# Linear attention with routed experts: SyncE's loads behind the scaled input's load, and GpSimd's scatters at the two ends of its step

## The edit

In SyncE's program of a step, the loads of x_in, ctxT and x_res stood first, ahead of the row blocks and of x_T, which waits for the second query product of the step. They now stand behind x_T, each for a group one step further back in the pipeline, that is, one step ahead of before. The row blocks come first. In GpSimd's program, the scatters to the output move from behind the product of z to the head of the step, ahead of the normalisation of `merge` (`scale2`) and of the scaling of x_T; `scale2` now stands before that scaling. The scatters into the buckets move to the end of the step, and wait for the end of the early sums (`s_o`) as long as there are groups to load.

```diff
@@ SyncE, step
-                if load and group_no(load) >= 2:
-                    sp.wait_ge(s_st1, n(load, 4, -4))
-                    load_rows(load)
-                if norm and group_no(norm) >= AHEAD:
-                    sp.wait_ge(s_v, n(norm, 2, -2))
-                    load_context(norm)
-                if attend:
-                    if group_no(attend) >= 2:
-                        added = held(sp, n(attend, 2, -2))
-                        sp.wait_ge(s_const, POOL_MADE)
-                        sp.wait_ge(s_x1, added)
-                    sp.dma_start(x_res[:, slot(attend), :, :], of_x(attend)).then_inc(s_xr[slot(attend)], 16)
                 for quad in (extra_slots_of(j), slots_of(j)):
                     load_slots(quad)
                 if load and group_no(load) >= 1:
                     sp.wait_ge(s_q, n(load, 2))
                     sp.dma_start(x_T[:, :, :], of_xT(load)).then_inc(s_xT, 16)
+                if load and 1 <= group_no(load) < NG - 1:
+                    upcoming = ((j + 1) // 2, (j + 1) % 2)
+                    sp.wait_ge(s_st1, n(upcoming, 4, -4))
+                    load_rows(upcoming)
+                if load and group_no(load) >= AHEAD:
+                    sp.wait_ge(s_v, n(load, 2, -2))
+                    load_context(load)
+                if project:
+                    if group_no(project) >= 2:
+                        added = held(sp, n(project, 2, -2))
+                        sp.wait_ge(s_const, POOL_MADE)
+                        sp.wait_ge(s_x1, added)
+                    sp.dma_start(x_res[:, slot(project), :, :], of_x(project)).then_inc(s_xr[slot(project)], 16)
@@ GpSimd, step
+                for quad in (extra_slots_of(j - 1), slots_of(j - 1)):
+                    scatter(quad)
+                if merge and j < STEPS - 2:
+                    scale2(merge)
                 if norm:
                     pool.wait_ge(s_xT, 16 * n(norm, k=1))
                     pool.wait_ge(s_scale, 16 * n(norm, k=1))
                     pool.tensor_tensor(x_T[:, :, :], x_T[:, :, :],
                                        scale[:, :].rearrange("p (o n) -> p o n", o=1).to_broadcast((P, KC, N)),
                                        ALU.mult).then_inc(s_xs, 1)
-                if merge and j < STEPS - 2:
-                    scale2(merge)
-                if not attend:
-                    for quad in (extra_slots_of(j - 1), slots_of(j - 1)):
-                        scatter(quad)
                 if attend:
                     pool.wait_ge(s_zinv, n(attend, k=1))
                     pool.tensor_tensor(z[:, :], z[:, :], u[:, :], ALU.mult).then_inc(s_zprod, 1)
-                    for quad in (extra_slots_of(j - 1), slots_of(j - 1)):
-                        scatter(quad)
...
-                if route and j < STEPS - 1:
-                    scatter_rows(route)
                 if load:
...
+                if route and j < STEPS - 1:
+                    if load:
+                        pool.wait_ge(s_o, n(attend, k=1))
+                    scatter_rows(route)
```

## The program it belongs to

```python
def attention(queries, keys, values):              # queries: layernorm(x); keys, values: ctx
    q = (queries @ Wq + bq).reshape(N, L, H, -1)
    k = (keys @ Wk + bk).reshape(N, L, H, -1)
    v = (values @ Wv + bv).reshape(N, L, H, -1)
    qp, kp = elu(q) + 1.0, elu(k) + 1.0
    # sums over t' <= t of kp[t'] v[t']^T, applied to qp[t]
    res = scan(...)
    Z = cumsum(qp, axis=1)
    return (res / Z).reshape(N, L, -1) @ Wo + bo

x = x + attention(layernorm(x), ctx, ctx)
h = relu(layernorm(x) @ W1 + b1)
sel = argmax(softmax(h @ W2 + b2))                 # one expert of 8 for each token
x = x + layernorm(x) @ expert_W[sel] + expert_b[sel]
```

## The kernel as it stood

| | before |
|---|---|
| median of 3 runs | 1240.89 us (1233.5 to 1241.03) |
| profiled execution | 1237.12 us, its span 1235.4 us |
| granted TensorE clock, mean | 0.954 |
| PE busy | 1086.7 us (88%), 15724 products |
| PE weight loads busy | 754.2 us (61%) |
| DVE busy | 882.8 us (71%) |
| ACT busy | 374.7 us (30%) |
| POOL busy | 661.3 us (54%) |
| DMA | 152.52 MB, mean 123 GB/s |

### Profiler output for the unedited kernel

How to read it: one execution, slowest core, us unless ns; L and a number is a source line. 1 busy time by engine, 2 the same in 40 slices (tenths; PEclk the granted TensorE clock), 3 DMA queues, 4 the chain that set the end, 5 groups by cost and what they waited for, 6 DMA issues and landing times.

```text
span 1235.4 us, 37612 instructions
## 1 busy us (share of the span) xinstructions
PE 1086.7 (88%) x15724; PEld 754.2 (61%) x15724; DVE 882.8 (71%) x1910; ACT 374.7 (30%) x581; POOL 661.3 (54%) x576
## 2 busy tenths in 40 slices
PE   5689999999999998999999999999989999987573
PEld 3356666666666666566666666666656666665462
DVE  4588888877777776876867687686768768684442
ACT  2223333433233323233332332333232333321220
POOL 3325555556645556655545665455566555354644
PEclk9889999999999999999999999999999999997887
DMA  5564344445445334444434444443344444231441
GB/s 162 149 185 113 113 113 123 121 130 145 128 134 137 88 118 135 130 138 138 122 85 135 136 131 136 139 125 88 126 138 130 134 143 108 57 123 36 147 148 50
DMA packets 90920, 152.52 MB, mean 123 GB/s; under 512 B 19325, under 2 KB 57856, under 8 KB 90624
## 3 DMA queue, kind: packets, MB, share of 16 engines
q1 hardware_dynamic: 67184, 107.03, 30.8%
q0 software_dynamic: 12672, 33.84, 7.6%
q10 hardware_dynamic: 10896, 9.25, 3.5%
HBM read 98.20 MB, written 36.13 MB: 109 GB/s over the span
## 4 chain that ended last, share of the span: by engine, by line
PE 56%; DVE 15%; issue 10%; another core or an unknown queue 8%; POOL 3%; ACT 3%; DMA 3%; SPq 1%; DVEq 0%; POOLq 0%
PE b_a L981 19%; PE b_s L1084 8%; PE b_b L986 8%; PE b_b L1031 5%; PE b_b L1041 5%; DVE stage L688 4%; PE b_s L1008 3%; DVE st L846 2%; PE b_s L1049 2%; PE b_s L1069 2%; DVE rows L797 2%; ACT x2n L607 2%; PE b_s L1021 2%; ACT x2T L613 1%
## 5 line engine op out<-in xcount | busy, mean ns | idle before, releaser
L688 DVE TENSOR_TENSOR stage<-b_s,causal 128x1024 f32<-128x1024 f32 x192 | 226.0, 1218 | 95.3 <-remote 77.6
L477 POOL DMA_INDIRECT buckets<-row,place x128 | 180.0, 1406 | 34.7 <-issue 34.7
L494 POOL TENSOR_TENSOR onehots<-onehots,onehot 128x32 bf16<-128x32 bf16 x32 | 7.8, 243 | 332.4 <-DVE place L831 271.2
L485 POOL DMA_INDIRECT out<-rows x136 | 141.9, 1043 | 53.3 <-issue 35.9
L981 PE MATMUL b_a<-x_T,wq_sb 128*128 128x512 f32 x256 | 146.0, 700 | 19.6 <-POOL x_T L502 12.5
L1031 PE MATMUL b_b<-stage,vsel 128*32 128x64 f32 x4096 | 104.0, 227 | 45.2 <-issue 40.0
L1031 PEld LDWEIGHTS b_b<-stage,vsel 128*32 128x32 f32 x4096 | 76.4, 112 | 95.9 <-issue 89.9
L981 PE MATMUL b_a<-ctxT,wk_sb 128*128 128x512 f32 x256 | 121.3, 617 | 10.6 <-DMA bias_k<-in_L_xattn_bk 9.2
L986 PE MATMUL b_b<-wo_sb,attT 128*128 128x256 f32 x512 | 120.7, 390 | 3.6 <-DVE attT L903 3.6
L986 PE MATMUL b_b<-wv_sb,ctxT 128*128 128x256 f32 x512 | 118.9, 385 | 0.0
L1084 PE MATMUL b_s<-we_sb,x3T 128*128 x464 | 115.7, 395 | 0.9 <-issue 0.9
(11 more groups left out here) (126 smaller groups left out, 1845.3 us busy)
## 6 DMA issues: line engine op xcount, KB each, us to landing
rows<-buckets SPq DMA_DIRECT2D x136, 130.0 KB
x_in<-in_x SPq DMA_DIRECT2D x32, 512.0 KB, 4.1
ctxT<-in_ctx SPq DMA_DIRECT2D x32, 512.0 KB
x_T<-in_xT SPq DMA_DIRECT2D x32, 512.0 KB, 3.5
qsel<-qp SPq DMA_DIRECT2D x256, 64.0 KB, 2.4
x_res<-in_x SPq DMA_DIRECT2D x32, 512.0 KB
scale<-scales ACTq DMA_DIRECT2D x32, 256.0 KB, 3.9
out<-rows POOLq DMA_INDIRECT x136
```

The lines of the kernel that those rows point to most:

```text
L477: pool.indirect_dma_start(buckets, bass.IndirectOffsetOnAxis(place[:, slot(route), t:t + 1], 0), row[:, slot(route), t, :], None).then_inc ...
L485: pool.indirect_dma_start(out.rearrange("t p n -> (t p) n"), bass.IndirectOffsetOnAxis(rows2[:, r, TOKEN:TOKEN + 1].bitcast(U32), 0), rows ...
L688: dve.tensor_tensor(dst.rearrange("p g h s q -> p g (h s) q"), b_s[:, :, 256 * t:256 * t + 256].rearrange("p g (a q) -> p g a q", q=C), ca ...
```

## On the chip

New time over old: 1.0036, so close to no change.

The changed kernel takes 1242.46 us (median of 42 runs, 1235.38 to 1250.99), the kernel before 1237.98 us (median of 42). The ratio is 1.0036, 95% interval 1.0023 to 1.0048: slower by a third of a per cent. The profiled execution took 1241.48 us, its span 1239.8 us.

What follows compares the result with a forecast made beforehand. TensorE, busy 88% of the span, was taken to bound the steady part. Per step 1.9 + 0.5 - 0.5 - 1.0 = 0.9 us won, 27 us over some 30 steps, gave 1213 us, 8 times in 10 between 1180 and 1246 us.

Steps and rivals of the forecast that it cites:

- 0.9 us won in each of some 30 steps: Whole step: 1.9 us for gaps, 0.5 us for clock, less 0.5 us new gaps and 1.0 us for scatters; 27 us.
- the gaps of 0.41 us: Mid-step small products of L1031: SyncE's load burst fills the DMA engines; four or five gaps go, about 1.9 us per step.
- 2.4 us per step for gaps and clock: TensorE, mid-step: gain per step of about 1.9 us from vanished gaps and 0.5 us from less halved clock.
- where I had counted 1.9 us: Small products of L1031, mid-step: four or five gaps of 0.41 us go in each step.
- where I had taken 0.5 us: Products after the mid-step gaps: halved clock goes in some steps, at most 1.6 us every second step, 0.5 us on average.
- The wait of the sum into row: VectorE's sum into row must see the later bucket scatters landed, starts about 1 us late; charged 1.0 us per step.
- an estimated landing of 2 us: Four bucket scatters, ending near 641, were taken to land 2 us later, ahead of VectorE's sum at 642.09.
- The 2.4 us of qsel: Profile page's figure for qsel, taken as the sign that the bucket scatters land in about 2 us.
- the strongest way to the other side: Scatters in the moved burst land 3 to 4 us late, costing 3 us a step; about 1270 us; over 1% slower: 0.13.
- 0.5 us of new gaps: Second early sums: the burst of loads, moved behind x_T, gives back about 0.5 us per step.

## Afterwards

### Why the prediction went wrong

The prediction was 1213 us, 2% faster, from 0.9 us won in each of some 30 steps. The main cause of the measured outcome: GpSimd's new order ends the gaps in TensorE's small products and at the same time makes VectorE's sum into `row` wait for bucket scatters that now leave at the end of the step. The two nearly cancel (1242.46 against 1237.98 us). With a third slot of `row`, which takes only that wait away, the changed kernel takes 1148.0 us; the same slot in the kernel before changes nothing (ratio 1.0008). That the measured time lies within the range of 1180 to 1246 us is luck: some 94 us were won where the terms made about 57 us, and some 94 us were lost again where they made 30 us.

- **What causes the gaps (wrong).** The prediction put the gaps of 0.41 us between TensorE's small products down to SyncE's loads, because the DMA engines were full at the time. With the loads alone moved away the gaps stayed (46.0 us at the late sums, at a DMA share of 0.19 to 0.37) and the kernel took 1292.2 us. With GpSimd's order alone changed, and the third slot, they were down from 61.0 us to 5.9 us, with none in runs of 64 small products at a DMA share of 1.07 to 1.13, and it took 1146.6 us. They go with GpSimd's indirect scatters: with the bucket scatters alone put back, 46.3 us of gaps came back at the early sums beside them (1223.4 us). In the kernel before, 59.4 of the 61.0 us of gaps in early scores, late sums and early sums lie in runs of products that have a scatter's record beside them (counted in its trace). For the scatters to the output, which stood beside the late sums, this place is the evidence, since no run moved them alone. Two things ran in that stretch, and I took the larger one; yet in the same trace 64 early sums ran in 0.86 us without a gap at a DMA share of 0.93 (634.66).
- **The size of the gain (too small).** I had 2.4 us per step for gaps and clock. The 23 later steps took 36.1 us before and 32.0 us with the change and the third slot, 4.1 us less. The gaps were worth more than their listed length: 64 late sums took 3.89 us with 1.65 us of gaps in them, and 1.10 us without, so 2.8 us went where I had counted 1.9 us. The early scores lost their gaps as well, which I had not counted. Over the whole kernel TensorE was busy 1086.7 us before and 1012.1 us in that run, 57.0 us of the difference in the late sums, early sums and early scores; its idle time fell by only 19.7 us, since the early scores' waits for masks grew from 4.2 to 35.8 us. The clock is part of it: between 300 and 1000 us the granted clock was 0.97 on average before and 1.00 in that run, and the query products took 724 ns and 624 ns each, which makes 0.8 us a step for the eight of them that read x_T, where I had taken 0.5 us.
- **The wait of the sum into row (right mechanism, mis-sized).** The term was 1.0 us per step, from an estimated landing of 2 us. From the end of the last scatter's record to the sum it took 3.7 us in a later step (626.79 to 630.51), with a median of 4.1 us over 22 of them, and the later steps lost 2.8 us to it (34.8 us with two slots, 32.0 us with three). The 2.4 us of qsel was no guide here: these scatters were issued among SyncE's loads, and with the DMA engines full their last packet ended 2.5 us behind the record in that step, against 1.1 us on idle engines in the kernel before. The Trainium skill has the reason to be careful here: "Perfetto Trace Analysis", section "DMA Instruction — SWDGE (GPSIMD)", says that the end in the profile of a DMA issued by GpSimd is the end of its descriptor generation, not of the data's movement. The trace agrees: the record ends at 626.79, the waiting sum starts at 630.51. So such a row can't carry a landing time.
- **The early steps (left out).** The sum took 30 equal steps. In the five steps ahead of the experts' blocks a step is only 29.5 us, the scatters leave after the output projection has begun, and the sum starts 5.1 to 5.7 us after the last one's record; these steps grew to 35.5 us and lost 30.0 us. This is the strongest way to the other side that the prediction named, at 3 us a step, but it came with 6 us in five steps and 2.8 us in the others.
- **The clock behind the wait (left out).** In each of the five early steps TensorE idled for 4.8 to 6.1 us ahead of four key products. The granted clock was 0.50 (1.2 GHz) by the end of that wait, and these products took 3.5 to 3.8 us where they take 1.98 us at full clock (2.4 GHz). Over the whole kernel the key products went from 617 ns each to 678 ns. I had counted the clock only on the side of the gain.
- **Moving the loads.** I expected a gain from it, less 0.5 us of new gaps. With three slots it makes no difference (1148.0 against 1146.6 us). With two it costs some 22 us (1242.5 against 1220.7 us), of which 12.6 us lie in the five early steps: the wait of the sum there is 42.5 us with the loads moved and 31.9 us without. The bucket scatters land among the moved loads, and their last packet ends 4.0 to 5.0 us behind the last record, against 1.6 to 3.5 us with the loads left in place. "DMA: Bandwidth & Descriptors" of the Trainium skill, section "Anatomy of one DMA — SWDGE (gpsimd) path", says that most of a DMA's fixed time is the receipt of the last byte, heaviest where HBM is the target. These scatters write to HBM, but most of their landing was packets still moving: 5.0 of 5.7 us in an early step, 2.5 of 3.7 us in a later one. The other 0.7 and 1.3 us hold the receipt, as far as the packets' own times don't, and VectorE's start.

What stays open: how a scatter of GpSimd's takes time from TensorE. The late scores, 32 small products, ran beside output scatters without a gap in the runs with the new order, while the late sums, 64 of them at a time, had gaps beside them in the old one; and with the bucket scatters put back, 64 late sums beside the first of four scatters ran without a gap, while the early sums beside the later ones had gaps. No run tells what makes the difference. Nor is it settled why moving the loads costs 50 us in GpSimd's old order: 19.3 us more gaps and 18.3 us of waits for x2n, which the kernel before doesn't have among its long ones, are in its lists, and the rest was not followed.

### What to carry to other kernels

When a stretch shows idle time that no wait explains, list all that runs beside it, look for the same work beside each of these alone, and move one at a time: full DMA engines were innocent here, and the few indirect scatters of GpSimd were not. When a store is moved later, look up who overwrites its source, and count from the landing and not from the end of the issuing record; if a buffer has two slots, the last step's store and this step's write meet at once, and a third slot of 4 KB per partition was worth 94 us. And put the sum up apart for stages whose steps differ in length: here the 29.5 us steps lost 6.0 us each to the wait, the 36.1 us steps 2.8 us.

### What the runs showed of the hardware that I had not expected

- Gaps in runs of small products stand beside GpSimd's scatters: 0.3 to 0.5 us between bursts of mostly two to ten products, at 66 to 133 GB/s of traffic. The same 64 late sums ran in 1.10 us beside 380 GB/s of SyncE's loads (672.03, GpSimd's new order and three slots).
- The copy of x2T by ScalarE, 2.4 us late in the kernel before, started within 0.1 us of the transposes' end once the scatters were elsewhere (transposes end at 643.43 and copy starts at 643.47 in the changed kernel). Its delay went with the gaps.
- A scatter into the buckets has a record of 0.96 to 1.22 us at the end of a full step, and of up to 2.13 us in its old place (1.96 us at 207.68, beside VectorE's scan); over the kernel the bucket scatters went from a mean of 1406 ns to 1036 ns with their new place.
- Behind four scatters of 130 KB to HBM, issued among SyncE's loads, the waiting sum started 2.4 to 5.1 us after the last record's end in the later steps and 5.1 to 5.7 us after it in the early ones; the last packet ended 5.0 us after it in one of these, and 1.1 us after it on idle DMA engines.
